# Low x1 and y in halves on GpSimd, and a scan one step closer behind the LSTM

## What was changed

GpSimd's low part of x1 and its sum for y are each issued as two instructions, one for each k; the second waits for the low part of the next scan state, which VectorE writes in the following step. The counts that others wait for are doubled. LAG is 10 in place of 11, so the scan, its inputs and the sum for y come a step earlier against the LSTM. Fill pieces are moved: out of v = 1 into v = 2, one of the down pieces out of v = 9 into v = 10, and two matmuls of a gate tile out of v = 21 into v = 20.

```diff
...
 
 
-LAG = PART + 3
+LAG = PART + 2
 
 
 IG_TILES, FO_TILES = (0, 1, 6, 7), (2, 3, 4, 5)
...
     -1: [("up", 0, 0, 0)],
     0: [("up", 0, 0, 1), ("up", 0, 1), ("up", 0, 2), ("up", 0, 3)],
-    1: [("up", 1, 0), ("up", 1, 1, 0)],
-    2: [("up", 1, 1, 1), ("up", 1, 2, 0)],
+    2: [("up", 1, 0), ("up", 1, 1), ("up", 1, 2, 0)],
     3: [("up", 1, 2, 1), ("up", 1, 3), ("up", 2, 0), ("up", 2, 1)],
     4: [("down", 0, 0)],
     5: [("down", 0, 1), ("up", 3, 0)],
     6: [("up", 3, 1), ("down", 1, 0), ("down", 1, 1)],
     7: [("down", 2, 0), ("down", 2, 1), ("up", 4, 0)],
     8: [("up", 4, 1), ("down", 3, 0), ("down", 3, 1)],
-    9: [("up", 5, 0), ("up", 5, 1), ("down", 4, 0)],
-    10: [("down", 4, 1), ("up", 6, 0)],
+    9: [("up", 5, 0), ("up", 5, 1)],
+    10: [("down", 4, 0), ("down", 4, 1), ("up", 6, 0)],
     11: [("up", 6, 1), ("down", 5, 0), ("down", 5, 1)],
     12: [("up", 7, 0), ("up", 7, 1), ("down", 6, 0)],
     13: [("down", 6, 1), ("up", 8, 0), ("up", 8, 1)],
...
     17: [("down", 9, 0), ("down", 9, 1)],
     18: [("turn",)],
-    20: [("gate", 0, 0), ("gate", 0, 1), ("gate", 0, 2), ("gate", 0, 3)],
-    21: [("gate", 0, 4), ("gate", 0, 5), ("gate", 0, 6)],
+    20: [("gate", 0, 0), ("gate", 0, 1), ("gate", 0, 2), ("gate", 0, 3), ("gate", 0, 4, 0, 2)],
+    21: [("gate", 0, 4, 2, 7), ("gate", 0, 5), ("gate", 0, 6)],
     22: [("gate", 0, 7)],
 }
 for j in range(8):
...
                 p = part_at(s, Y_AFTER)
                 if p is not None:
-                    sp.wait_ge(y_ready, p + 1)
+                    sp.wait_ge(y_ready, KD * (p + 1))
                     sp.dma_start(out[:, :, PTOK * p:PTOK * (p + 1)], y[:, p % 2].rearrange("p k t b -> p k (t b)"))\
                         .then_inc(y_stored[p % 2], 16)
             for r in range(2):
...
                     pool.wait_ge(lo_ready, s + 2)
 
+            def behind_s_lo(scan):
+
+                if 0 <= scan < T - 1:
+                    pool.wait_ge(s_lo_ready, scan + 2)
+
             def add_leaked(scan):
                 add = s_add[:, scan // PART % 2, scan % PART].rearrange("p b k n -> p k b n")
                 pool.wait_ge(z_ready, scan // PART + 1)
...
                     if v == X1_SPLIT_AT and c > 0:
                         pool.wait_ge(x1_high, c + 1)
-                        behind_h(s)
-                        pool.tensor_tensor(x1_p[1][:, c % 2], x1T[:, c % 3], x1_p[0][:, c % 2], ALU.subtract)\
-                            .then_inc(x1_low, 1)
+                        for k in range(KD):
+                            if k == 0:
+                                behind_h(s)
+                            else:
+                                behind_s_lo(scan)
+                            pool.tensor_tensor(x1_p[1][:, c % 2, k], x1T[:, c % 3, k], x1_p[0][:, c % 2, k],
+                                               ALU.subtract).then_inc(x1_low, 1)
                     for half in range(2):
                         if v == X2_LOW_AT[half]:
                             toks = slice(PTOK * half, PTOK * (half + 1))
...
                     wait(pool, y_stored[p % 2], 16 * (p // 2))
                     pool.wait_ge(s_hist_ready, PART * (p + 1))
-                    behind_h(s)
-                    pool.tensor_tensor(y[:, p % 2].rearrange("p k t b -> p k (t b)"), z_of[p % 2],
-                                       s_hist[:, p % 2].rearrange("p k t b -> p k (t b)"), ALU.add).then_inc(y_ready, 1)
+                    for k in range(KD):
+                        if k == 0:
+                            behind_h(s)
+                        else:
+                            behind_s_lo(scan)
+                        pool.tensor_tensor(y[:, p % 2, k].rearrange("p t b -> p (t b)"), z_of[p % 2][:, k],
+                                           s_hist[:, p % 2, k].rearrange("p t b -> p (t b)"), ALU.add)\
+                            .then_inc(y_ready, 1)
                 for c, v in live(s):
                     if v == POW_AT:
                         pool.wait_ge(logits_ready, c + 1)
...
                     dve.wait_ge(h2_ready, PART * (p + 1))
                     dve.wait_ge(x2_ready, 2 * c + half + 1)
-                    wait(dve, y_ready, p - 1)
+                    wait(dve, y_ready, KD * (p - 1))
                     dve.scalar_tensor_tensor(
                         out=z_of[p % 2], in0=h2[:, p % 2].rearrange("p k t b -> p k (t b)"), scalar=0.5,
                         in1=x2T[:, c % 2, :, PTOK * half:PTOK * (half + 1)], op0=ALU.mult, op1=ALU.add)\
...
                     if v == X1_SPLIT_AT and c == 0:
                         dve.wait_ge(x1_high, 1)
-                        dve.tensor_tensor(x1_p[1][:, 0], x1T[:, 0], x1_p[0][:, 0], ALU.subtract).then_inc(x1_low, 1)
+                        dve.tensor_tensor(x1_p[1][:, 0], x1T[:, 0], x1_p[0][:, 0], ALU.subtract).then_inc(x1_low, KD)
                     for q in HID_EARLY_AT:
                         if v == HID_EARLY_AT[q]:
                             glu_hid(c, q, hid).then_inc(glu_done, 1)
...
                 return add(to, W[0], a[1])
 
-            def gate_tile(c, half, n):
+            def gate_tile(c, half, n, first=0, end=7):
                 which, j = TILES[n]
                 ps, tile = (ig_ps, IG_TILES[j]) if which == "ig" else (fo_ps, FO_TILES[j])
                 toks, cols = slice(PTOK * half, PTOK * (half + 1)), slice(P * tile, P * (tile + 1))
...
                         pe.wait_ge(w_low, split_count("Wx_3"))
                     pe.wait_ge(x2_low, 2 * c + half + 1)
-                add(to, bias_parts[:, :], pick_tok[:, tile], start=(j == 0))
-                for k in range(KD):
-                    ins = add_split(to, [w[:, k, cols] for w in Wx_p], [a[:, k, toks] for a in x2_p])
+                if first == 0:
+                    add(to, bias_parts[:, :], pick_tok[:, tile], start=(j == 0))
+                products = [(k, w_part, a_part) for k in range(KD) for w_part, a_part in ((0, 0), (1, 0), (0, 1))]
+                for k, w_part, a_part in products[max(first - 1, 0):end - 1]:
+                    ins = add(to, Wx_p[w_part][:, k, cols], x2_p[a_part][:, k, toks])
                 if half == 1 and n == len(TILES) - 1:
                     ins.then_inc(inputs_done, 1)
 
...
                 if part == 0 and only != 1:
                     if q == 0:
-                        pe.wait_ge(x1_low, c + 1)
+                        pe.wait_ge(x1_low, KD * (c + 1))
                         wait(pe, gelu_done, E * c - 1)
                     elif q == 1:
                         wait(pe, gelu_done, E * c)
...
 
             def router(c):
-                pe.wait_ge(x1_low, c + 1)
+                pe.wait_ge(x1_low, KD * (c + 1))
                 if c == 0:
                     pe.wait_ge(w_low, split_count("router"))
                     pe.wait_ge(two_ready, 1)
```

## The program it belongs to

```python
# the LSTM's step, on x2; A has the gates i, f, o, g
A = xw_t + prev_h @ Wh
next_c = sigmoid(f) * prev_c + sigmoid(i) * tanh(g)
next_h = sigmoid(o) * tanh(next_c)
# the scan's step, on z = x2 + h
gate = sigmoid(h @ Wh.T + z_t @ Wz.T + b)
h_new = tanh(h * (1 - alpha) + gate * z_t)
# the output
y = z + h_new
```

## The kernel as it stood

| what | value |
|---|---|
| median of 3 runs | 1252.82 us (1252.62 to 1253.14) |
| profiled execution's own time | 1253.34 us |
| its span | 1251.5 us |
| TensorE matmul busy | 1189.9 us (95%) |
| VectorE busy | 1115.3 us (89%) |
| ScalarE busy | 758.5 us (61%) |
| GpSimd busy | 424.2 us (34%) |
| chain that ended last | PE 80%, DVE 12%, ACT 4% |

### Profiler output for the unedited kernel

How to read it: one execution, slowest core, us unless ns; L and a number is a source line. 1 busy time by engine, 2 the same in 40 slices (tenths; PEclk the granted TensorE clock), 3 DMA queues, 4 the chain that set the end, 5 groups by cost and what they waited for, 6 DMA issues and landing times.

```text
span 1251.5 us, 78858 instructions
## 1 busy us (share of the span) xinstructions
PE 1189.9 (95%) x31764; PEld 1098.4 (88%) x31764; DVE 1115.3 (89%) x7280; ACT 758.5 (61%) x3844; POOL 424.2 (34%) x1302
## 2 busy tenths in 40 slices
PE   4799999999999999999999999999999999999973
PEld 4689999999999999999999999999999999999863
DVE  5889999999999999999999999999999999999764
ACT  3556666666666666666666666666666666666543
POOL 3113333333333333333333333333332333332222
PEclk8999999999999999999999999999999999999855
DMA  9000000000000000000000000000000000000000
GB/s 305 7 7 11 13 9 10 13 12 11 13 13 12 7 13 12 11 13 12 9 10 13 12 11 13 13 9 11 12 13 11 13 13 8 6 9 8 6 7 8
DMA packets 34622, 22.44 MB, mean 18 GB/s; under 512 B 19280, under 2 KB 33232, under 8 KB 34256
## 3 DMA queue, kind: packets, MB, share of 16 engines
q1 hardware_dynamic: 33024, 17.31, 4.9%
q10 hardware_dynamic: 1232, 0.10, 0.1%
HBM read 13.20 MB, written 4.19 MB: 14 GB/s over the span
## 4 chain that ended last, share of the span: by engine, by line
PE 80%; DVE 12%; ACT 4%; issue 3%; POOL 1%; DMA 0%; ACTq 0%; POOLq 0%; DVEq 0%
PE fo_ps L830 21%; PE ig_ps L830 18%; PE up_ps L830 18%; PE tok_ps L830 15%; PE scan_ps L830 8%; DVE gate_sums L748 3%; ACT cell_gates L519 2%; DVE moe_sum L647 1%; DVE parts L771 1%; ACT tanh_c L522 1%; DVE h_both L792 1%; DVE hid_hi L661 1%; DVE glu_tmp L654 1%; DVE s_both L761 1%; DVE h L794 1%
## 5 line engine op out<-in xcount | busy, mean ns | idle before, releaser
L830 PE MATMUL fo_ps<-h_both,Wh_lo 128*128 128x8 f16 x4096 | 257.1, 168 | 20.2 <-DVE h_both L792 14.9
L830 PEld LDWEIGHTS fo_ps<-h_both,Wh_lo 128*128 128x128 f16 x4096 | 183.7, 97 | 91.0 <-DVE h_both L792 68.1
L830 PE MATMUL fo_ps<-h_both,Wh_hi 128*128 128x16 f16 x4096 | 250.7, 169 | 0.6
L438 POOL TENSOR_TENSOR leaked<-s_hist,leak 128x16 f32<-128x16 f32 x511 | 112.8, 221 | 395.3 <-ACT s_hist L483 395.3
L510 ACT ACTIVATE cell_gates<-gate_sums 128x48 f32<-128x48 f32 x512 | 124.4, 243 | 178.3 <-DVE gate_sums L748 177.8
L748 DVE TENSOR_REDUCE gate_sums<-fo_ps 128x16 f32<-128x32 f32 x1024 | 192.4, 188 | 36.9 <-PE fo_ps L830 31.1
L519 ACT ACTIVATE cell_gates<-gate_sums 128x16 f32<-128x16 f32 x512 | 110.4, 216 | 164.4 <-DVE gate_sums L748 162.4
L830 PE MATMUL up_ps<-x_hi,W1e_hi 128*128 128x128 f16 x1024 | 191.6, 219 | 2.8 <-DVE hid_hi L661 2.1
L830 PE MATMUL up_ps<-x_lo,W1e_hi 128*128 128x128 f16 x1024 | 191.9, 219 | 0.0
L830 PE MATMUL up_ps<-x_hi,W1e_lo 128*128 128x128 f16 x1024 | 191.7, 219 | 0.0
L482 ACT ACTIVATE s_both<-s_links 128x16 f16<-128x16 f32 x511 | 117.7, 230 | 106.0 <-DVE s_links L799 93.3
(11 more groups left out here) (164 smaller groups left out, 4521.1 us busy)
## 6 DMA issues: line engine op xcount, KB each, us to landing
x_in<-x_dram SPq DMA_DIRECT2D x32, 128.0 KB, 2.9
out_dram<-y SPq DMA_DIRECT2D x64, 64.0 KB, 2.0
W1e_sb<-W1e_dram SPq DMA_DIRECT2D x4, 512.0 KB, 9.2
W2e_sb<-W2e_dram SPq DMA_DIRECT2D x4, 512.0 KB, 8.9
w_sb<-w_dram SPq DMA_DIRECT2D x3, 512.0 KB, 7.9
Wx_sb<-Wx_dram SPq DMA_DIRECT2D x1, 1024.0 KB, 10.0
Wh_sb<-Wh_dram SPq DMA_DIRECT2D x1, 1024.0 KB, 11.2
gateW<-L_W_dram SPq DMA_DIRECT2D x2, 256.0 KB, 3.4
```

The lines of the kernel that those rows point to most:

```text
L438: pool.tensor_tensor(leaked[:, :, :], was, leak[:, :, :], ALU.mult).then_inc(leaked_ready, 1)
L830: return mm(to, w, a, start=start, stop=True, skip_group_check=True)
```

## Forecast, written ahead of the run

TensorE's fill was taken to end most LSTM steps, the recurrence through VectorE and ScalarE those with little fill. Gains of 5.3 + 0.5 + 1.5 = 7.3 us gave 1245.5 us, range 1239.5 to 1250.5.

## On the chip

The kernel needs nearly the same time, 0.27% less.

The changed kernel takes 1249.90 us (median of 13 runs, 1248.47 to 1251.34) against 1253.12 us before (13 runs, 1252.31 to 1254.86): a ratio of 0.9973, with a 95% interval of 0.9966 to 0.9981. That is 3.2 us faster, under half of the 7.3 us forecast. The profiled execution took 1248.73 us.

A forecast was written before the change was run, and what follows sets the result against it.

The forecast's parts named there:

- The halves of x1: Step with GpSimd's low part of x1: VectorE's low part of the scan state ends 0.17 us earlier, 31 chunks: 5.3 us.
- One scan step less at the end: At the end the scan runs alone; ten steps behind saves one 1.66 us step, less about 0.2 us: 1.5 us.
- The moved pieces: Down 4 and the split gate tile exchange work between neighbouring, already full steps: 0.5 us gain in all.
- The feared way to a slower kernel: GpSimd's row in one step makes the scan link 0.25 us late, pushing two steps per chunk: about 1260 us; slower 0.06.

## Looking back

### Why the prediction was right in two terms and wrong in the third

The measured outcome, 3.2 us faster (1253.12 to 1249.90 us), is mainly the difference of two effects in the loop. The low part of x1 in halves gains 5.0 us over the loop, and the fill laid for the closer scan loses 6.7 us in another step of each chunk. Three smaller gains, 2.2 and 2.5 us in the loop and 1.3 at the end, turn that into a gain. The prediction had the first effect and not the second.

In what follows v is the place of an LSTM step in its chunk of 16, and the step at v lasts from one start of the high part of the LSTM's state h to the next, the one at v. Fill is what TensorE does in a step for other chunks: up and down pieces of the experts and gate tiles, which are inputs of the LSTM's gates. The gate sums are VectorE's sums of the input gates; the tanh and the low part of the scan state are ScalarE's and VectorE's part in the scan that runs behind the LSTM. The mean length of a step and the sums of gains and losses are taken over steps 17 to 479, some 29 at each v.

**The halves of x1: right.** The prediction took 0.17 us in each of 31 chunks, 5.3 us, because GpSimd's 0.67 us subtraction held up VectorE's low part of the scan state and with it the gate sums. The step with the subtraction (v = 2) fell from 2.453 to 2.282 us on average. With the subtraction put back in one piece in the changed kernel, the step was at 2.473 us again and the kernel slower than before (ratio 1.0020). With x1 alone in halves and the scan inputs left in that step, it was at 2.293 us. So it is the halving, not the matmuls that left the step. Only the count was too high: chunk 0 has its subtraction on VectorE, and those of chunks 1 to 3 start at 23.2, 48.5 and 84.9 us, before the scan's first low part at 87.5. In the 28 steps that are left the gain was 5.0 us.

What was held up is an instruction with two inputs in SBUF. The sum of the f gates, which reads PSUM and ran wholly beside the same 0.67 us of GpSimd, took 0.19 us there, and it takes 0.18 to 0.19 without GpSimd at work. In the kernel before:

```profile
632.14 0.19 DVE L748 TENSOR_REDUCE gate_sums<-fo_ps 128x16 f32<-128x32 f32 x1
```

The Trainium skill, "GPSIMD Engine Reference", section "1. Specifications", says that GpSimd's SBUF interfaces are shared with VectorE and contend with its instructions that have two SBUF inputs; the trace agrees, with 0.38 us for 0.17 in that instruction.

**One scan step less at the end: right.** Forecast 1.5 us, of 1.66 us a step less the second half of the last y. Measured from the last h to the end: 24.37 us before and 23.04 after, 1.33 us.

**The moved pieces: wrong, and this is what took the gain.** The prediction said that the other moved pieces exchange work between neighbouring, already full steps, and gave them a gain of 0.5 us. It weighed TensorE's work and not who waits for its last piece. The scan's 14 input matmuls for the second part of a chunk now come where v = 9, and the down piece that stood last there has gone to v = 10. So the up matmuls of unit 5, one of the experts, end that fill, some 0.5 us after VectorE starts on the next h. ScalarE takes unit 5's Gelu ahead of the tanh of the scan state, in program order, and stands waiting 0.43 us for those matmuls. The tanh comes 0.38 us later than before, and VectorE's low part of the scan state and the gate sums, which VectorE takes behind that, each 0.25 us later. The step at v = 10 went from 2.259 to 2.492 us: 6.7 us lost. Against that, 2.2 us were won back at v = 11 (2.321 to 2.244 us), where TensorE started its step 0.31 us after h before and 0.23 after the change, as the scan inputs no longer come right ahead of it; no run took these alone.

That the order and not only the load does it was shown by moving one gate tile behind the up matmuls of that fill. With the same work on TensorE, the Gelu started 0.2 us earlier and the step fell to 2.331 us; the kernel took 1247.20 us beside 1256.22 for the one before on that chip, a ratio of 0.9931 against 0.9973 for the change as made. The 0.07 us left go with TensorE's late start, 0.31 us after h in place of 0.23. With the tile left out altogether TensorE started on time, but the step came only to 2.302 us: the Gelu was no earlier, and the gate sums still came 0.04 us late behind the tanh and the low part of the scan state.

**The sum for y: not in the forecast.** Before, each of a chunk's two sums, 0.53 us on GpSimd, cost its step 0.07 to 0.10 us: VectorE's low part of the scan state took 0.25 us beside it. In the kernel before, the step at v = 14:

```profile
659.30 0.52 POOL L426 TENSOR_TENSOR y<-s_add,s_hist 128x128 f32<-128x128 f32 x1 [1.21 <-DVE h_both L805]
...
659.60 0.25 DVE L761 TENSOR_TENSOR s_both<-s_hist,s_both 128x16 f16<-128x16 f32 x1
```

Now one of them stands behind GpSimd's low part of x2, where it costs nothing (the step at v = 6 fell from 2.344 to 2.244 us). The other still costs 0.09, a step earlier (v = 13, 2.250 to 2.336, while v = 14 fell from 2.318 to 2.247). Together that is 2.5 us gained. It comes from the place, not from the halves: with y in one piece the changed kernel had the same steps (v = 6 at 2.246 us, v = 13 at 2.346). A part of the gain at v = 6 may be the two gate matmuls that left the fill before it, since TensorE started 0.27 us after h there and now starts after the usual 0.23; no run took them apart. In the second half of y the loss only changes its victim, from the low part of the scan state to parts, VectorE's products of the LSTM's gates. The prediction put this at nothing, so it is in part luck that the time came as near to the forecast as it did.

The sum in the changed kernel's loop: -5.0 + 6.7 - 2.2 - 2.5 = -3.0 us, and the whole traced loop is 1166.82 - 1163.61 = 3.2 us shorter; the rest lies in the other steps. With the 1.3 us at the end the span shrinks by 4.6 us; the medians of 13 runs say 3.2 us, with an interval of some 2.4 to 4.3 us. The profiled run was one of the faster ones (1248.73 us).

**The feared way to a slower kernel did not come.** Low x2, both halves of y, the leaked state and its addition stand in a row on GpSimd in the step after v = 4, but that step keeps 2.25 us, and the scan link behind them starts 0.18 us after the next h, as before.

### What to carry to other kernels

When fill is moved between steps of a pipelined loop, counting each step's matmuls is not enough: ask which piece ends the step, which engine waits for it in program order, and what that engine has queued behind. A long GpSimd instruction was worth cutting where it held up a short VectorE instruction on the critical path; where the second piece fell beside other such instructions, cutting only moved the loss. A per-step table of one marker instruction, before and after, separates gains and losses that the total hides.

### What the runs showed of the hardware that was not expected

Half the elements did not take half the time on GpSimd when VectorE was busy with a two-input SBUF instruction. A half of y (128x64) takes 0.34 us alone and 0.61 beside hid_lo, longer than the whole sum (128x128) took before, 0.53 us. Hid_lo keeps its 0.41 us, and the parts instruction behind it takes 0.28 us in place of 0.19, as the timeline of the changed kernel shows:

```profile
656.18 0.41 DVE L686 TENSOR_TENSOR hid_lo<-hid,hid_hi 128x256 f16<-128x256 f32 x1
...
656.20 0.61 POOL L439 TENSOR_TENSOR y<-s_add,s_hist 128x64 f32<-128x64 f32 x1 [0.17 <-DVE s_both L775]
...
656.58 0.28 DVE L785 SCALAR_TENSOR_TENSOR parts<-cell_gates 128x32 f32<-128x32 f32 x1
```

So a long VectorE instruction that was running first kept its time and GpSimd's stretched; a short one that came second ended only after GpSimd's, at 656.86 against 656.81 us.
